# Rotary embedding beside attention: the half exchange moves into ScalarE's copy, and VectorE's sine product reads PSUM

## The diff under test

ScalarE copies each projection in two halves of 64 partitions and exchanges them, GpSimd's product with the cosine becomes one of 128 partitions, and VectorE's product with the sine reads `proj_ps` instead of `taken`. The next fill of the bank now waits for `sin_made` instead of `proj_taken`. Of GpSimd's waits those on its own earlier splits go, and one remains on `turn_split`.

```diff
@@ GpSimd
-            pool.sem_inc(cos_made, 2 * len(ROPES))
-            pool.sem_inc(turn_made, len(ROPES))
-            pool.sem_inc(turn_split, len(ROPES))
-            made = {"turn": len(ROPES), "split": len(ROPES)}
...
+            for s in (cos_made, turn_made, turn_split):
+                pool.sem_inc(s, len(ROPES))
...
                         pool.wait_ge(proj_taken, now(k, len(ROPES), r + 1))
-                        pool.wait_ge(turn_made, made["turn"])
-                        pool.wait_ge(turn_split, made["split"])
-                        if not first:
-                            pool.wait_ge(x_split, made["x"])
-                            pool.wait_ge(w_split, made["w"])
-                            pool.wait_ge(wo_split, made["wo"])
-                        nc.gpsimd.tensor_tensor(turned[r % 2][0:64], taken[r % 2][64:128], cos[64:128, pos], ALU.mult).then_inc(cos_made, 1)
-                        pool.wait_ge(cos_made, 2 * now(k, len(ROPES), r) + 1)
-                        nc.gpsimd.tensor_tensor(turned[r % 2][64:128], taken[r % 2][0:64], cos[0:64, pos], ALU.mult).then_inc(cos_made, 1)
-                        pool.wait_ge(cos_made, 2 * now(k, len(ROPES), r + 1))
-                        made["turn"] += 1
+                        pool.wait_ge(turn_split, now(k, len(ROPES), r - 1))
+                        nc.gpsimd.tensor_tensor(turned[r % 2][:], taken[r % 2][:], cos[:, pos], ALU.mult).then_inc(cos_made, 1)
+                        pool.wait_ge(cos_made, now(k, len(ROPES), r + 1))
                         pool.wait_ge(sin_made, now(k, len(ROPES), r + 1))
@@ ScalarE
-                            nc.scalar.activation(taken[r % 2][:], proj_ps[:], ACT.Copy).then_inc(proj_taken, 1)
+
+                            nc.scalar.activation(taken[r % 2][0:64], proj_ps[64:128], ACT.Copy)
+                            nc.scalar.activation(taken[r % 2][64:128], proj_ps[0:64], ACT.Copy).then_inc(proj_taken, 1)
@@ VectorE
                         dve.wait_ge(proj_taken, now(k, len(ROPES), r + 1))
                         dve.wait_ge(turn_made, now(k, len(ROPES), r - 1))
-                        nc.vector.tensor_tensor(turn_sin[r % 2][:], taken[r % 2][:], sin[:, pos], ALU.mult).then_inc(sin_made, 1)
+                        nc.vector.tensor_tensor(turn_sin[r % 2][:], proj_ps[:], sin[:, pos], ALU.mult).then_inc(sin_made, 1)
@@ TensorE, bank_free
                     else:
-                        pe.wait_ge(proj_taken, now(k, len(ROPES), rope_of(*use) + 1))
+                        pe.wait_ge(sin_made, now(k, len(ROPES), rope_of(*use) + 1))
```

More of the change, by code:

```diff
@@ L303, in _ @@
             pool.sem_inc(wo_split, SPLITS)
-            pool.sem_inc(cos_made, 2 * len(ROPES))
-            pool.sem_inc(turn_made, len(ROPES))
-            pool.sem_inc(turn_split, len(ROPES))
-            made = {"turn": len(ROPES), "split": len(ROPES)}
-            for name, positions in (("x", SPLIT_X), ("w", SPLIT_W), ("wo", SPLIT_WO)):
-                made[name] = SPLITS + sum(runs(at(positions, n), SPLITS, True, False) for n in range(FIRST, FIRST + STEPS))
+            for s in (cos_made, turn_made, turn_split):
+                pool.sem_inc(s, len(ROPES))
             pool.memset(ident[:], 0.0).then_inc(const_step, 1)
@@ L333, in body @@
                         nc.gpsimd.tensor_tensor(lo, turned[r % 2][:], hi.bitcast(F32), ALU.subtract).then_inc(turn_split, 1)
-                        made["split"] += 1
                     use = fill_at(n - 1)
@@ L356, in body @@
                         lower_parts(pool, nc.gpsimd, k, n, first, last)
-                        for name, positions in (("x", SPLIT_X), ("w", SPLIT_W), ("wo", SPLIT_WO)):
-                            made[name] += runs(at(positions, n), SPLITS, first, last)
             run_rounds(pool, body)
```

## The program it belongs to

```python
def _rotate_half(x):
    d = x.shape[-1] // 2
    return jnp.concatenate([-x[..., d:], x[..., :d]], axis=-1)
q = (hidden_states @ Wq.T).reshape(b, s, NH, HD)      # b 2, s 1024, NH 16, HD 128, hidden 256
k = (hidden_states @ Wk.T).reshape(b, s, NKV, HD)     # NKV 4
v = (hidden_states @ Wv.T).reshape(b, s, NKV, HD)
q = q * cos + _rotate_half(q) * sin
k = k * cos + _rotate_half(k) * sin
scores = jnp.einsum('bqhd,bkhd->bhqk', q, k) * scale   # then causal mask and softmax
out = jnp.einsum('bhqk,bkhd->bqhd', attn, v).reshape(b, s, NH * HD)
return out @ Wo.T
```

## Where the time went without the edit

| | before |
|---|---|
| median of 3 | 1502.95 us |
| profiled execution: its own time, its span | 1505.3 us, 1503.5 us |
| busy PE, DVE, ACT, POOL | 1272.7, 1008.6, 853.7, 821.2 us |
| GpSimd products with the cosine, L347 and L349 | 80 of 1321 ns and 80 of 1457 ns |
| GpSimd addition, L353 (128 partitions) | 80 of 1290 ns |
| ScalarE copies to `taken`, L401 | 598 ns (median, 100 to 860 us) |

### One profiled run, no edit

The page is one execution under the profiler, slowest core; times in us unless marked ns, Lnnn a source line. Parts: engine busy times, 40 slices in busy tenths (PEclk is TensorE's granted clock), DMA queues, the critical chain, the costliest instruction groups (busy, mean ns, idle before and its releaser), DMA issues. The chain is left out here.

```text
span 1503.5 us, 27954 instructions
## 1 busy us (share of the span) xinstructions
PE 1272.7 (85%) x8732; PEld 1122.7 (75%) x8732; DVE 1008.6 (67%) x2012; ACT 853.7 (57%) x1875; POOL 821.2 (55%) x798
## 2 busy tenths in 40 slices
PE   4899999999999999999999975431297999999966
PEld 2798888898898898898898875310164999999954
DVE  2677777776777777777776775600021999999956
ACT  2666666665665656665665546200011899999942
POOL 4654745744755646556546300477501788888850
PEclk8999999999999999999999995665588999999979
DMA  6320141110321200413000010232202888888868
GB/s 221 101 72 1 53 124 41 39 48 1 103 74 54 62 12 1 136 40 102 15 1 1 1 32 1 51 112 102 74 0 59 246 256 265 260 260 260 262 208 275
DMA packets 100292, 151.27 MB, mean 101 GB/s; under 512 B 10410, under 2 KB 73038, under 8 KB 100196
## 3 DMA queue, kind: packets, MB, share of 16 engines
q1 hardware_dynamic: 89156, 124.75, 27.7%
q0 software_dynamic: 11040, 25.30, 5.0%
HBM read 92.51 MB, written 62.46 MB: 103 GB/s over the span
## 5 line engine op out<-in xcount | busy, mean ns | idle before, releaser
L500 DVE TENSOR_REDUCE neg_max<-scores 128x1 f32<-128x256 f32 (+7 forms) x256 | 192.7, 753 | 186.6 <-PE scores L610 185.9
L418 ACT ACTIVATE pt_hi<-pt 128x512 fp32r<-128x512 f32 (+3 forms) x384 | 174.8, 490 | 218.9 <-PE pt L619 217.0
L468 DVE TENSOR_TENSOR pt_lo<-pt,pt_hi 128x512 fp32r<-128x512 f32 (+3 forms) x384 | 200.3, 549 | 23.6 <-ACT pt_hi L418 19.9
L538 PE MATMUL o_ps<-pt_hi,v_hi 128*128 128x256 f32 (+1 forms) x640 | 193.4, 302 | 16.5 <-DVE o_lo L476 16.4
L391 ACT ACTIVATE probs<-scores,neg_max 128x256 f32<-128x256 f32 (+7 forms) x256 | 190.1, 742 | 22.7 <-DVE neg_max L500 21.8
L347 POOL TENSOR_TENSOR turned<-taken,cos 64x512 f32<-64x512 f32 x80 | 105.6, 1321 | 159.5 <-ACT taken L401 155.2
L539 PE MATMUL o_ps<-pt_lo,v_hi 128*128 128x256 f32 (+1 forms) x640 | 179.6, 281 | 0.0
L540 PE MATMUL o_ps<-pt_hi,v_lo 128*128 128x256 f32 (+1 forms) x640 | 179.1, 280 | 0.0
L619 PE MATMUL pt<-ident,probs 128*128 128x128 f32 x1152 | 168.3, 273 | 6.1 <-DVE pt_lo L468 6.0
L333 POOL TENSOR_TENSOR q_lo<-turned,q_hi 128x512 fp32r<-128x512 f32 x64 | 82.7, 1292 | 154.1 <-ACT q_hi L428 154.1
L1105 POOL DMA_INDIRECT results_dram<-y_sb,dest x134 | 145.4, 1085 | 32.7 <-issue 28.8
(11 more groups left out here) (186 smaller groups left out, 3656.2 us busy)
## 6 DMA issues: line engine op xcount, KB each, us to landing
rows_dram<-empty SPq DMA_DIRECT2D x32, 919.1 KB
up_raw<-in_up SPq DMA_DIRECT2D x69, 368.0 KB
x_in<-rows_dram SPq DMA_DIRECT2D x68, 258.0 KB
parts<-results_dram SPq DMA_DIRECT2D x16, 768.0 KB, 9.7
down_raw<-in_down SPq DMA_DIRECT2D x69, 128.0 KB
down_raw<-in_down_tail SPq DMA_DIRECT2D x69, 112.0 KB
w_raw<-in_w SPq DMA_DIRECT2D x8, 768.0 KB, 9.0
x_raw<-in_xT SPq DMA_DIRECT2D x8, 512.0 KB, 4.7
```

Of the source, the lines that this page charges most:

```text
L418: nc.scalar.activation(pt_hi[m // 2 % 2][:, a:z, P * (m % 2):P * (m % 2) + P], pt_ps[c % 2][:, 0:P * (z - a)].rearrange("p (k q) -> p k q" ...
L468: nc.vector.tensor_tensor(pt_lo[m // 2 % 2][part], pt_ps[c % 2][:, 0:P * (z - a)].rearrange("p (k q) -> p k q", q=P), pt_hi[m // 2 % 2][pa ...
L500: nc.vector.tensor_reduce(neg_max[:, n % 4:n % 4 + 1], scores_ps[n % 2][:, score_cols(n)], AX.X, ALU.max, negate=True).then_inc(max_made, 1)
L538: nc.tensor.matmul(out, lh, rh, start=first, stop=False)
```

## Forecast, written ahead of the run

The prediction took TensorE to bound attention, busy 291.7 of 300 us. It added 26 us of bank waits to 1503 and took off 9, near 1518 by its sum, and predicted 1517 us, range 1502 to 1532.

## On the chip

The kernel needs nearly the same time, 0.41% more.

The kernel after takes 1509.45 us (median of 10, 1508.15 to 1511.86) against 1503.59 us for the one before (median of 10): ratio 1.0041, 95% interval 1.0032 to 1.0051. It is slower, by 5.9 us; 14 were forecast.

The account below looks back on a forecast made before the run.

Parts of the forecast that it names:

- The bank wait: TensorE's fills directly behind a rotated projection, 64 times, wait for the sine product to free the bank: mean 0.4 us, 26 us.
- its 0.75 us: In the stretch shown, a 0.7 us sine behind a 1.23 us row maximum frees the bank late: TensorE stands 0.75 us.
- ScalarE's second copy: An added copy in each of 80 projections, about 0.6 us each, 48 us, on an engine with slack.
- What comes back: TensorE's waits for `o_lo` and `pt_lo` behind a shorter sine shrink: perhaps 9 us back.
- The sine at 0.68 us: VectorE's sine product, sharing no SBUF operand of `taken` with GpSimd, falls from 1.23 to 0.68 us: 44 us off VectorE.
- GpSimd's saved product: One GpSimd product of 1.3 us less in each of 80 projections, about 105 us, all of it idle time's.
- The other side: VectorE, relieved of 44 us, always frees the bank in time; TensorE's waits shrink 8 us, to 1495 us; faster 0.13.

## Afterwards

### Why the prediction was right in direction and wrong in size

Forecast were 1517 us, 14 us slower; measured were 5.9 us slower. The sum in the prediction has a slip: 1503 + 26 - 9 is 1520, not 1518, and no reason is given for the step from there to 1517.

The main cause of the outcome is shown: the one PSUM bank for projections is handed on when VectorE's sine product ends and no longer when ScalarE's copy does, and TensorE, which bounds attention, stands for it. With this wait alone put into the kernel before, it took 1539.0 instead of 1503.6 us. What made the loss small is the sine's reading of PSUM: with it added, 1508.1 us.

The parts, by the start of attention's last row maximum in kernels that differ by one thing each, each read from one trace: 881.7 us before; 917.4 with the bank held (+35.7); 883.7 with the sine from PSUM (-33.7); 879.3 with GpSimd's product in one (-4.4; this kernel leaves the exchange of the halves out for the cosine); 884.9 with the second copy, which is the kernel after (+5.6). The sum is +3.2 us.

- **The bank wait was forecast at 26 us**, as 64 fills with a mean of 0.4 us. Right: TensorE's matmuls start 3.5 us per 32 steps late for the sine, 28 us in the eight rounds of attention. They are four places of 32 steps (0.7, 1.1, 0.7 and 0.7 us) and small ones in two more. Where many products stand between the two fills, the wait is 0.07 us or nothing, as forecast. The place from which the prediction took its 0.75 us, ahead of a row maximum over eight key tiles but with few products between, waits 0.79 us. The 1.1 us, behind a key, holds 0.6 us of ScalarE's second copy, which the prediction did not put there.
- **What comes back was forecast at 9 us, from a shorter sine. This is the step that failed.** The other waits for VectorE (for the low parts `o_lo` and `pt_lo`, the residual `resid` and `v_lo`) fell from 5.5 to 2.5 us per 32 steps, 24 us in all. The prediction sized the sine by its median, 1.23 us, and left out `resid`. But TensorE waits behind particular sines, and the two longest are among them, 1.82 and 1.75 us, which start just behind a GpSimd instruction (by 0.01 and 0.08 us at 483.46 and 491.95 us of the trace before). In the first three rows of this table each delay goes with the length of its own sine, one for one, where the bank is not held. Its second and third columns are the kernel after with the sine read from SBUF and the bank handed on by the copies, and the same with the sine on half of its columns (sine, then TensorE's delay behind it, us):

| | before | exchange, bank not held | the same, half the sine | before, bank held | after |
|---|---|---|---|---|---|
| end of the eight-tile half (five to eight key tiles): `pt_lo` | 1.24, 0.94 | 0.68, 0.39 | 0.42, 0.12 | 1.23, 0.94 | 0.68, 0.38 |
| end of the four-tile half (up to four key tiles): `o_lo` | 1.08, 0.54 | 1.68, 1.13 | 1.41, 0.87 | 1.08, 0.53 | 0.68, 0.14 |
| behind the query ahead of a value's fill: `o_lo` | 1.75, 1.42 | 1.66, 1.33 | 1.40, 1.06 | 1.07, 0 | 0.68, 0 |
| behind a key: `resid` | 1.82, 1.03 | 0.74, 0.07 | 0.42, 0 | 0.69, 0 | 0.69, 0 |

By the first three columns a sine of 0.68 us takes 0.56, 0.40, 1.07 and 1.03 us off these waits, and behind a key about 0.46 us of it return as a wait for `o_lo`: by this estimate 2.6 us per 32 steps, 21 of the 24 us, are the sine's length at those places. That the bank wait stands in for a wait behind it is seen in the third row alone, where the held bank took the whole delay of 1.42 us though the sine still took 1.07: 0.7 us of it, by the same rule, and about half of that comes again as a longer wait for `v_lo` (0.3 us). No kernel had the PSUM sine without the held bank, so the division is an estimate.

The sine got shorter in two ways. With the bank held and the sine still from SBUF, 15 us of the 24 came back: TensorE is later, and the sine then meets less of GpSimd's work. Behind a key it starts when 0.13 us of the addition are left and takes 0.69 us instead of 1.82; behind the query it starts 0.75 us behind GpSimd's product, instead of 0.08, and takes 1.07 us instead of 1.75. Reading PSUM brought the other 9 us off these waits, and 24 us off the bank wait itself (5.9 to 2.9 us per 32 steps).

- **The sine at 0.68 us**, from a PSUM subtraction of 0.676: measured 0.681. Right. The reason given, that it no longer shares `taken` with GpSimd, is too narrow: the sine of 1.82 us stood beside GpSimd's addition, which does not read `taken`.
- **GpSimd's saved product was called idle time's.** In the steady state it is: with the sine from PSUM and one copy, 32 steps take 106.97 us with two products and 106.98 with one. At the start, where the first query is made and nothing covers it, it brought 3.6 us (first row maximum 3.6 us sooner with the one product than without it).
- **ScalarE's second copy was put down at nothing, "on an engine with slack".** It costs 5.6 us (107.57 instead of 106.98 us per 32 steps, and 0.9 us at the start). ScalarE has slack on average, but behind a key projection VectorE is already free and waits 0.58 us for the second copy, and TensorE for VectorE.
- **The other side**, that the bank is always free in time (1495 us), did not come: TensorE stood 28 us for it.
- A kernel with the sine ahead of the row maximum ended attention 3.6 us sooner than the kernel after, where 17 were expected; in the four-tile half two copies and the sine fill nearly the same time.

Open: attention ends 3.2 us later in the profiled executions, while the medians differ by 5.9 us. A part is the choice of execution: the profiled one of the kernel before took 1505.3 us, 1.7 above its median of 1503.6, that of the kernel after 1509.7, 0.2 above its own. The rest is not explained; the ten executions of the kernel before spread over 5 us (1501.4 to 1506.2).

### What to carry to other kernels

When a reader of a shared PSUM bank changes, time the bank from the fill's end to the last reader's end, with every instruction that stands ahead of that reader on its engine, and compare it with the work that TensorE has until the next fill. To size what a shorter instruction gives back, take its length at the places behind which the bounding engine waits, and not its median: here these were 1.75 and 1.82 us against 1.23. An engine with slack on average can be the last to finish at one place of the pattern; look at the tightest place, not at the share.

### What the runs showed of the hardware

A product of 128x512 float32 on VectorE took 0.680 to 0.692 us in every one of 71 (100 to 860 us of the kernel after) with one operand in PSUM, but 0.753 to 1.825 us in the kernel before, with both inputs in SBUF. With both in SBUF and GpSimd idle it took 0.681 to 0.682 us (the 30 sines that met no GpSimd instruction in the kernel with the exchange but without the held bank). So PSUM was not the faster source; it kept out of GpSimd's way. At 483.46 us of the kernel before the sine began 0.01 us behind GpSimd's addition, which ended at 484.74, and ended itself at 485.28, 0.54 later: it stood for nearly the whole addition. The Trainium skill, "SBUF — State Buffer", section "SBUF: two separate sides", says that a VectorE instruction with two SBUF inputs and a GpSimd instruction that reads SBUF exclude each other for a whole instruction. The trace agrees (1.82 us against 0.68).

Fewer partitions did not shorten anything: GpSimd's product took 1.28 us on 64 partitions (median) and 1.29 on 128, ScalarE's copy 0.59 to 0.60 us on 64 and 0.60 on 128. So work on two halves of the partitions costs either engine twice the time: the change halves GpSimd's product and doubles ScalarE's copy.
